# A guard folded into the key sums, and another order of ScalarE's work in cross-attention

## What was changed

ScalarE's copies of a group are two functions with a semaphore each; at g = 5 the second stands behind the square of the keys. The exponentials stand first in a step. GpSimd no longer makes `cguard`; VectorE takes the maximum of the plain sum and the variance times 64e-16. The sum is no longer divided by 64, so the factor 64**-0.5 of the queries is left out of `qkg` and given to the copy of the latents' scores.

```diff
--- before.py
+++ after.py
@@ -175,7 +175,6 @@
         cve = sb("cve", [P, 2, FULL + 1])
         crs = sb("crs", [P, 2, FULL + 1])
         csd = sb("csd", [P, FULL + 1])
-        cguard = sb("cguard", [P, 2, FULL + 1])
         sdT = sb("sdT", [FULL + 1, P])
         sd_part = sb("sd_part", [FULL + 1, 2, P], F32R)
         kss = sb("kss", [P, 2, 2, H])
@@ -235,7 +234,7 @@
 
         cstat = sem("cstat"); caggr = sem("caggr"); ctx_ready = sem("ctx_ready")
         sdT_mm = sem("sdT_mm"); sdT_evac = sem("sdT_evac")
-        sd_rest = sem("sd_rest"); xs_split = sem("xs_split"); xs_rest = sem("xs_rest"); xs_side = sem("xs_side")
+        sd_rest = sem("sd_rest"); xs_split = sem("xs_split"); xs_rest = sem("xs_rest"); xs_small = sem("xs_small"); xs_side = sem("xs_side")
         k_mm = sem("k_mm"); k_sq = sem("k_sq"); k_ss = sem("k_ss"); k_r = sem("k_r"); s_norm = sem("s_norm"); s_max = sem("s_max")
         ls_mm = sem("ls_mm"); ls_evac = sem("ls_evac")
         max_ready = sem("max_ready"); maxT_mm = sem("maxT_mm"); max_diag = sem("max_diag"); mbc_mm = sem("mbc_mm"); mbc_evac = sem("mbc_evac")
@@ -446,7 +445,6 @@
                 n = of.stop - of.start
                 then(pool.tensor_scalar(cve[:, k, of], cmv[:, k, of, 1], LN_EPS, None, ALU.add))
                 then(pool.tensor_tensor(crs[:, k, of], cve[:, k, of], neg_half[:, 0:n], ALU.pow))
-                then(pool.tensor_scalar(cguard[:, k, of], cve[:, k, of], 1e-16, None, ALU.mult))
                 if b and part == 0:
                     pool.wait_ge(sdT_mm, b)
                 pool.tensor_tensor(csd[:, of], cve[:, k, of], crs[:, k, of], ALU.mult).then_inc(ctx_ready, 1)
@@ -1099,14 +1097,20 @@
                 b, g = divmod(n, NG)
                 if g == 0:
                     act.wait_ge(ctxT_in[b % 2], 48 * (b // 2 + 1))
-                    act.wait_ge(sd_in[b % 2], 32 * (b // 2 + 1))
                 if n >= 3:
                     act.wait_ge(k_mm, n - 2)
                     act.wait_ge(xs_rest, n - 2)
                     act.wait_ge(xs_side, n - 2)
                 k = 256 if g < NG - 1 else TAIL
-                A(xs[n % 3][:, 0, 0:k], ctxT[b % 2][:, 0, 256 * g:256 * g + k], ACT.Copy)
-                A(xs[n % 3][0:96, 2:4, 0:k], ctxT[b % 2][0:96, 1:2, 256 * g:256 * g + k].broadcast_to([96, 2, k]), ACT.Copy).then_inc(xs_split, 1)
+                A(xs[n % 3][:, 0, 0:k], ctxT[b % 2][:, 0, 256 * g:256 * g + k], ACT.Copy).then_inc(xs_split, 1)
+
+            def split_small(n):
+
+                b, g = divmod(n, NG)
+                if g == 0:
+                    act.wait_ge(sd_in[b % 2], 32 * (b // 2 + 1))
+                k = 256 if g < NG - 1 else TAIL
+                A(xs[n % 3][0:96, 2:4, 0:k], ctxT[b % 2][0:96, 1:2, 256 * g:256 * g + k].broadcast_to([96, 2, k]), ACT.Copy).then_inc(xs_small, 1)
 
             def scale_context(n):
 
@@ -1146,7 +1150,7 @@
                 if b >= 4:
                     act.wait_ge(olat_mm, b - 3)
                     act.wait_ge(y_mm, b - 3)
-                A(lat_tile(b), spare_bank(b)[lat_rows(b), 0:D], ACT.Copy).then_inc(ls_evac, 1)
+                A(lat_tile(b), spare_bank(b)[lat_rows(b), 0:D], ACT.Copy, scale=DH ** -0.5).then_inc(ls_evac, 1)
 
             def evac_turned_sum(b):
                 act.wait_ge(yT_mm, b + 1)
@@ -1178,8 +1182,9 @@
             evac_values(1)
             evac_sd(0)
             evac_queries()
-            split_high(0)
-            split_high(1)
+            for n in range(2):
+                split_high(n)
+                split_small(n)
             for j in range(4):
                 fold_high_part(j)
             act.wait_ge(fold_high, 4)
@@ -1188,14 +1193,18 @@
                 b, g = divmod(u, NG)
                 if g == 5 and b == 7:
                     evac_tokens(0, misc)
+                if 0 <= u - SUM < groups:
+                    exponentials(u - SUM)
                 if u + 2 < groups:
                     split_high(u + 2)
+                    if g != 5:
+                        split_small(u + 2)
                 if u < groups:
                     scale_context(u)
-                if 0 <= u - SUM < groups:
-                    exponentials(u - SUM)
                 if u < groups:
                     square_keys(u)
+                if g == 5 and u + 2 < groups:
+                    split_small(u + 2)
                 if u == 1:
                     twin(2, 5)
                 if g == 0 and b < B:
@@ -1381,7 +1390,7 @@
             def split_side(n):
 
                 b, g = divmod(n, NG)
-                dve.wait_ge(xs_split, n + 1)
+                dve.wait_ge(xs_small, n + 1)
                 k = 256 if g < NG - 1 else TAIL
                 v, side_ = xs[n % 3], ctxT[b % 2][:, 1, 256 * g:256 * g + k]
                 for j in range(2):
@@ -1397,8 +1406,8 @@
                 then(V.tensor_reduce(kss[0:r, n % 2, 0:k].rearrange("p t h -> p (t h)"), ksq[n % 2][0:r, 0:k, :].rearrange("p t (h d) -> p (t h) d", h=H), AX.X, ALU.add))
                 if g == 0:
                     dve.wait_ge(ctx_ready, 2 * (b + 1))
-                V.scalar_tensor_tensor(kg_[0:r, n % 2, 0:k], kss[0:r, n % 2, 0:k], 1.0 / DH,
-                                       cguard[0:r, b % 2, 2 * g:2 * g + k].unsqueeze(2).broadcast_to([r, k, H]), ALU.mult, ALU.max).then_inc(k_ss, 1)
+                V.scalar_tensor_tensor(kg_[0:r, n % 2, 0:k], cve[0:r, b % 2, 2 * g:2 * g + k].unsqueeze(2).broadcast_to([r, k, H]), DH * 1e-16,
+                                       kss[0:r, n % 2, 0:k], ALU.mult, ALU.max).then_inc(k_ss, 1)
 
             def norm_scores(n):
                 b, g = divmod(n, NG)
@@ -1494,7 +1503,7 @@
             for c in range(2):
                 last = V.tensor_scalar(wkv[0:CH[c], c, :], wkv_raw[0:CH[c], c, :], lnx_g[0:CH[c], c:c + 1], None, ALU.mult)
             last.then_inc(wkv_scaled, 1)
-            V.scalar_tensor_tensor(qkg[:], qg[:], DH ** -0.5, kg[:], ALU.mult, ALU.mult).then_inc(qkg_ready, 1)
+            V.tensor_tensor(qkg[:], qg[:], kg[:], ALU.mult).then_inc(qkg_ready, 1)
             norm_apply(0, X, xn)
             dve.wait_ge(ln_out, NT)
             norm_stats(1, xn)
```

## The computation

```python
xn = layernorm(x, ln_x_g, ln_x_b)          # context, eps 1e-5
ln = layernorm(latents, ln_l_g, ln_l_b)
q = ln @ Wq.T
kv = jnp.concatenate([xn @ Wkv.T, ln @ Wlkv.T], axis=1)
...
# rmsnorm: norm = sqrt(sum(x*x)) * DH**-0.5; x / max(norm, 1e-8) * gamma
qn = rmsnorm(q, qn_g) * SCALE              # SCALE = DH**-0.5, DH = 64
kn = rmsnorm(k, kn_g)
attn = jnp.einsum('bhid,bhjd->bhij', qn, kn)
attn = softmax(where(full_mask, attn, -max))
out = jnp.einsum('bhij,bhjd->bhid', attn, v)
```

## The kernel as it stood

| what | value |
|---|---|
| time, median of 3 runs | 522.01 us (521.84 to 523.51) |
| the profiled execution's own time | 520.81 us |
| span of the profiled execution | 519.0 us |
| mean granted TensorE clock | 0.964 |
| busy: PE / DVE / ACT / POOL | 83% / 78% / 46% / 48% |
| DVE busy from 170 to 208 us | 35.57 of 38 us |
| ACT busy in the same stretch | 21.23 us |
| POOL busy in the same stretch | 22.70 us |

### One profiled run, no edit

How to read it: one execution, slowest core, us unless ns; L and a number is a source line. 1 busy time by engine, 2 the same in 40 slices (tenths; PEclk the granted TensorE clock), 3 DMA queues, 4 the chain that set the end, 5 groups by cost and what they waited for, 6 DMA issues and landing times.

```text
span 519.0 us, 6624 instructions
## 1 busy us (share of the span) xinstructions
PE 431.1 (83%) x2042; PEld 334.5 (64%) x2042; DVE 405.3 (78%) x969; ACT 237.8 (46%) x547; POOL 250.3 (48%) x264
## 2 busy tenths in 40 slices
PE   3786557779799889887998988887997877899996
PEld 0364335567677677675786867774474765678885
DVE  5847799999999999999988896625659556887776
ACT  0238645267466564664654744331233125335551
POOL 5451956658558557576484553001431232445550
PEclk9999988889999999999899999899999988889999
DMA  8605842022141041222200000920000000000001
GB/s 248 179 1 148 237 135 56 2 90 53 51 141 50 3 141 50 76 67 58 90 3 1 1 1 15 406 97 0 0 2 0 1 0 0 1 1 1 0 2 41
DMA packets 23976, 31.80 MB, mean 61 GB/s; under 512 B 2955, under 2 KB 19653, under 8 KB 23941
## 3 DMA queue, kind: packets, MB, share of 16 engines
q1 hardware_dynamic: 23940, 31.38, 19.6%
HBM read 30.69 MB, written 0.52 MB: 60 GB/s over the span
## 4 chain that ended last, share of the span: by engine, by line
DVE 34%; PE 30%; POOL 21%; issue 8%; ACT 4%; DMA 2%; SPq 1%; DVEq 0%; POOLq 0%; ACTq 0%
PE bank L573 29%; POOL kr L483 12%; DVE kss L1397 5%; DVE arena L1409 4%; DVE arena L1445 3%; DVE split_b L1388 3%; POOL crs L448 3%; DVE cst L1334 2%; DVE arena L1604 2%; DVE arena L1618 1%; DVE kguard L1400 1%; POOL split_b L472 1%; DVE big L1319 1%; POOL cguard L449 1%; DMA mask_in<-in_p_mask 1%
## 5 line engine op out<-in xcount | busy, mean ns | idle before, releaser
L573 PE MATMUL bank<-keyq,split_b 128*128 128x512 f32 (+2 forms) x724 | 171.0, 384 | 21.2 <-DVE split_b L1678 6.7
L573 PEld LDWEIGHTS bank<-keyq,split_b 128*128 128x128 f32 (+1 forms) x724 | 124.7, 194 | 51.3 <-issue 18.0
L483 POOL TENSOR_TENSOR kr<-kguard,neg_half 128x8 f32<-128x8 f32 (+1 forms) x56 | 94.4, 1686 | 103.5 <-DVE kguard L1400 103.1
L573 PE MATMUL bank<-arena 128*128 128x193 f32 (+4 forms) x528 | 103.4, 340 | 18.5 <-ACT arena L1133 9.0
L573 PEld LDWEIGHTS bank<-arena 128*128 128x128 f32 (+2 forms) x528 | 86.9, 195 | 31.1 <-issue 13.9
L1126 ACT ACTIVATE arena<-bank 128x512 f32<-128x512 f32 (+1 forms) x56 | 31.5, 563 | 59.9 <-PE bank L573 59.4
L573 PE MATMUL bank<-split_b,keyq 128*128 128x512 f32 x204 | 51.7, 405 | 0.1
L1409 DVE TENSOR_TENSOR arena<-bank,kr 128x512 f32<-128x512 f32 (+1 forms) x56 | 36.1, 645 | 19.3 <-POOL kr L483 19.1
L1388 DVE TENSOR_TENSOR split_b<-arena,split_b 32x256 fp32r<-32x256 f32 (+1 forms) x112 | 48.0, 428 | 2.5
L573 PEld LDWEIGHTS bank<-split_b,keyq 128*128 128x128 f32 x204 | 39.1, 197 | 8.0 <-DVE split_b L1669 0.2
L472 POOL TENSOR_TENSOR split_b<-arena,split_b 128x256 fp32r<-128x256 f32 (+1 forms) x56 | 38.2, 682 | 10.1 <-ACT split_b L1109 10.0
(11 more groups left out here) (222 smaller groups left out, 620.5 us busy)
## 6 DMA issues: line engine op xcount, KB each, us to landing
arena<-in_ctx SPq DMA_DIRECT2D x16, 576.0 KB, 4.4
arena<-in_p_ctxT SPq DMA_DIRECT2D x8, 800.5 KB, 6.7
arena<-in_p_ctxT SPq DMA_DIRECT2D x8, 400.2 KB, 7.1
arena<-in_p_experts SPq DMA_DIRECT2D x1, 2688.0 KB, 18.4
arena<-in_p_experts SPq DMA_DIRECT2D x1, 2304.0 KB, 12.2
arena<-in_p_experts SPq DMA_DIRECT2D x1, 1536.0 KB, 6.4
X<-in_x SPq DMA_DIRECT2D x1, 512.0 KB, 3.7
arena<-in_t_Wlkv SPq DMA_DIRECT2D x1, 512.0 KB, 7.0
```

The source lines that it names most:

```text
L483: pool.tensor_tensor(kr[0:r, n % 2, 0:k], kg_[0:r, n % 2, 0:k], neg_half[0:r, 0:4 * k].rearrange("p (t h) -> p t h", h=H), ALU.pow).then_i ...
L573: return nc.tensor.matmul(out_, l, r, start=start, stop=stop, skip_group_check=shared)
```

## A guess before measuring

The prediction took VectorE, waiting for GpSimd's power behind the guard, to bound the loop. Guard terms 1.9 + 0.8 + 0.6 + 0.8 = 4.1 us, ScalarE's order nothing, gave 517.9 us, between 515.2 and 520.8.

## Measured

Run time went down by 0.77%.

| kernel | median | ratio to before, 95% interval |
|---|---|---|
| before | 522.93 us (11 runs, 519.52 to 523.67) | |
| changed | 518.62 us (11 runs, 514.96 to 521.61) | 0.9923 (0.9897 to 0.9949) |

The change makes the kernel 4.3 us faster by the medians, 0.8% (4.0 us by the ratio). The changed kernel's times spread over 6.7 us and largely follow TensorE's mean granted clock (0.970 in a run of 515.25 us, 0.947 in one of 521.61 us). The profiled execution, with a span of 513.2 us, is its fastest run (clock 0.967).

A forecast was written before the change was run, and what follows sets the result against it.

The forecast's parts named there:

- VectorE's waits for GpSimd's power bound the loop at a turn: Between about 52 and 323 us VectorE sets the pace; its only weighty waits are for GpSimd's power, 18.0 us in 31.
- each middle turn gives 0.47 us: Step making the next batch's second scales: VectorE's 0.63 us wait falls to a 0.16 us signal; four turns give 1.9 us.
- The rest of the sum: Guard's gain outside the four similar turns: 0.8 us in the first batch, 0.6 into the second, 0.8 at the last.
- The first two steps of the loop: First batch: waits of 1.88 and 1.12 us, each behind a guard of about 0.4 us, give 0.8 us together.
- the turn into the second batch: At the turn from the first batch into the second, removing the guard should give about 0.6 us.
- the last: At the last turn, with a wait of 1.72 us, removing the guard should give the whole 0.8 us.
- ScalarE's order is worth nothing: Exponentials moved forward and small-row copy behind the square lie off the path: ScalarE's 4.60 us standstill goes unnoticed; given nothing.
- The way to the other side: Late copy makes VectorE wait 0.6 us plus some 0.3 at seven turns, 6.3 against 4.1: 524.2 us; slower given 0.07.

## Looking back

### Why the prediction was right, and which term was too small

**The outcome and its cause.** The forecast was 517.9 us; 518.62 us was measured, 4.3 us less than before, all from the guard instruction (`cguard`) that GpSimd no longer executes. With the guard folded into the sums alone the kernel took 517.05 us, with ScalarE's new order alone 521.99 us, against 522.95 us of the kernel before in the same runs, and with the instruction put back into the changed kernel, though nothing reads it, 521.93 us. A turn below is the steps g = 0 to 2 of a batch, in which GpSimd makes the next batch's scales; the middle turns are those of the third to the sixth batch.

**That VectorE's waits for GpSimd's power bound the loop at a turn** was right. In the step in which GpSimd makes the next batch's second scales VectorE waited 0.63 us; now it does not, and with the instruction put back unread it waits 0.62 us again.

**That each middle turn gives 0.47 us** was the term mis-sized; it is 0.95 us. Three batches took 105.53 us before (multiplications at 145.42 and 250.95 us) and take 102.69 us now (143.07 and 245.76 us). The forecast counted only the one visible wait, and down to a floor of 0.16 us. The step with this wait lost 0.65 to 0.67 us (around 197 us, 5.24 to 4.59 us from one multiplication of the scores to the next), for the wait went altogether. The step behind it lost 0.04 us. The step ahead of it lost 0.19 to 0.32 us, most where VectorE's small maximum shrank from 0.49 to 0.17 us (from 0.36 or 0.37 us in the other two turns). That maximum showed no idle time, only a longer duration: it ended 0.03 us behind GpSimd's subtraction that makes the context's low part (192.81 to 193.55 us), which the first guard instruction, 0.41 us just ahead of it, had pushed onto it. Now that subtraction comes earlier beside it, and the maximum ends 0.04 us behind it after its usual 0.17 us. So the cost of the first guard stood in a busy row.

**The rest of the sum.** The first two steps of the loop gave 0.27 and 0.36 us, 0.6 where 0.8 was forecast; the turn into the second batch gave 0.4 with the guard alone (0.6 forecast), the last 0.6 (0.8 forecast). The last turn's second guard instruction took 0.27 us, not 0.77, so it had less to give. With 3.8 us for the four middle turns the guard gives 5.4 us in the loop, not 4.1. The profiled loop of the changed kernel is 6.3 us shorter than before: these 5.4 us, 0.5 us in the first batch from ScalarE's order (below), and 0.3 us in one step of the second batch, in this execution alone.

**That ScalarE's order is worth nothing** was right in its reason and incomplete in its consequence. ScalarE's waits for the deviations fell from 33.6 to 2.3 us with the order alone, and the time moved by no more than 1 us. In the first batch it gave 0.5 us (4.70 to 4.19 us in one step, also with the order alone), since GpSimd's low-part subtraction, which waited 0.68 us for ScalarE's copy, no longer came late and beside VectorE's running maximum. That took 1.20 us before and 0.69 now:

```profile
73.44 0.73 POOL L472 TENSOR_TENSOR split_b<-arena,split_b 128x256 fp32r<-128x256 f32 x1 [0.68 <-ACT split_b L1109]
73.52 1.20 DVE L1424 TENSOR_TENSOR arena<-arena 128x512 f32<-128x512 f32 x1
```

But the new order also lets TensorE reach the turn sooner and idle there, 1.6 to 3.2 us where it was at most 1.4. In 9 of 20 such turns, over the five traces with the new order, the keys behind the pause then ran slow, 3.57 to 4.12 us for ten matmuls against 2.55, and VectorE waited up to 1.0 us in them; in 12 middle turns with the old order none of that was seen. While the guard instruction stood in its place, a slow turn cost nothing (4.97 to 5.15 us for the step with VectorE's wait, against 5.24); once it is gone, two slow turns cost 2.0 us together (5.26 and 5.93 us against 4.57). That the total lands at the forecast is therefore in part luck, a cancellation: 5.4 us from the guard, not 4.1, less something near 1 us from the order (1.4 us between the medians of the changed kernel and of the one with the guard folded alone). The traces show how the order can cost time; the size is not shown, as the two kernels' intervals overlap (ratios 0.9938 and 0.9917 to before on one chip).

**The way to the other side** was that ScalarE's late copy of the small rows makes VectorE wait 0.9 us in each of seven batches. It did not: in the profiled executions VectorE has no wait for that copy, which came 4 us before its reader needed it.

### What to carry to other kernels

Where one engine is bound by another that works without a pause, count every instruction of that stretch, the ones without a wait beside them too, and look for rows that last longer than their neighbours: a collision shows as a long busy row and not as idle time. Moving the instruction inside the stretch did not help here (523.19 us with it behind the keys' power, 521.93 us in front); taking it out did. Freeing an engine that is off the path can make a third engine run ahead and idle, so look at the granted clock behind the new pause before calling it free. And a change tried beside a bottleneck can look free until the bottleneck is gone, as ScalarE's order did here.

### What the runs showed of the hardware

A short GpSimd instruction that started beside VectorE's subtraction of two arrays in SBUF lasted as long as that did. The guard (128x7) took 0.26 us in the run that had it behind the keys' power, beside VectorE's statistics (200.15 us), and in the kernel before 0.77 us from 197.92 us, beside the subtraction of 197.89 to 198.58 us. In the changed kernel the product in its place took 0.77 us from 194.28 us, beside the subtraction of 194.29 us; with the instruction behind the keys' power it took 0.21 us in a turn where the subtraction began later (198.27 and 198.58 us). In the other direction VectorE's maximum of 0.17 us lasted 0.49 us beside GpSimd's low-part subtraction. The Trainium skill, "SBUF — State Buffer", section "Who interferes with whom", says that a VectorE instruction with two SBUF inputs contends with a GpSimd instruction that reads SBUF, and calls the port pair that they share an exclusive lock; these rows agree. GpSimd's power does not behave as if it held such a lock to its end: in the changed kernel the power of the scales ran from 263.80 to 265.30 us, and VectorE's subtraction of two SBUF arrays began inside it, at 264.31 us, and took its usual 0.69 us. But a power that itself started inside VectorE's running maximum took 1.79 to 1.82 us (18 cases over all traces) instead of 1.49 to 1.51 us.

TensorE's clock did not fall behind every one of the pauses of 1.6 to 3.2 us, but in 9 of 20, and behind a pause of 3.06 us near the loop's end in 6 of 8 traces; what decides between them was not isolated.
